# Self-attention: the order of two TensorE transposes at the end of a batch's step

**Profiler page.** One profiled execution on the slowest core, in us unless ns is written; L12 is line 12 of the kernel. 1 busy time (PEld: TensorE's weight loads), 2 busy tenths in 40 slices (PEclk: granted clock), 3 DMA queues, 4 the chain that ended last, 5 costly groups with the idle time before them and its releaser, 6 DMA issues.

```text
span 2364.8 us, 46599 instructions
## 1 busy us (share of the span) xinstructions
PE 2173.5 (92%) x19368; PEld 1819.7 (77%) x19368; DVE 1335.5 (56%) x1919; ACT 1072.7 (45%) x1842; POOL 879.9 (37%) x738
## 2 busy tenths in 40 slices
PE   6899996999889988987999999996899999999998
PEld 5799985887766667876777777774888888888887
DVE  5655545877679984436666666663544444435332
ACT  4344434333167764533555555554443334334432
POOL 1211117677524324531122111110655555555553
PEclk9999997999989999998999999999999999999999
DMA  6434425565364436641111111111644343443331
GB/s 199 138 124 133 130 82 179 201 238 206 136 203 132 142 106 239 254 147 62 41 40 50 41 50 41 39 35 58 210 132 148 121 131 118 150 132 112 109 114 45
DMA packets 107057, 293.56 MB, mean 124 GB/s; under 512 B 14424, under 2 KB 18360, under 8 KB 100216
## 3 DMA queue, kind: packets, MB, share of 16 engines
q1 hardware_dynamic: 86624, 229.63, 30.2%
q0 software_dynamic: 18720, 60.29, 7.0%
q10 hardware_dynamic: 1504, 0.68, 0.1%
HBM read 221.36 MB, written 69.18 MB: 123 GB/s over the span
## 4 chain that ended last, share of the span: by engine, by line
PE 78%; DVE 9%; ACT 7%; DMA 3%; issue 2%; POOL 1%; SPq 0%; POOLq 0%; DVEq 0%; ACTq 0%
PE ps L109 19%; PE ps L111 18%; PE ps L110 18%; PE ps L1586 4%; PE ps L1605 3%; PE ps L1623 3%; DVE f_arena L973 3%; ACT f_arena L1501 2%; PE ps L1140 2%; ACT f_arena L1088 1%; DMA f_arena<-mem_n 1%; PE ps L615 1%; DVE f_arena L969 1%; PE ps L1151 1%; DVE f_arena L965 1%
## 5 line engine op out<-in xcount | busy, mean ns | idle before, releaser
L109 PE MATMUL ps<-r_arena 128*128 128x512 f32 (+6 forms) x2410 | 905.9, 376 | 43.9 <-DVE r_arena L177 20.0
L177 POOL TENSOR_TENSOR r_arena<-f_arena,r_arena 128x512 fp32r<-128x512 f32 (+1 forms) x438 | 587.4, 1366 | 878.0 <-ACT r_arena L199 439.8
L111 PE MATMUL ps<-r_arena 128*128 128x512 f32 (+6 forms) x2410 | 884.1, 367 | 0.0
L110 PE MATMUL ps<-r_arena 128*128 128x512 f32 (+6 forms) x2410 | 883.7, 367 | 0.0
L109 PEld LDWEIGHTS ps<-r_arena 128*128 128x128 f32 (+2 forms) x2410 | 456.5, 189 | 137.4 <-issue 32.3
L111 PEld LDWEIGHTS ps<-r_arena 128*128 128x128 f32 (+2 forms) x2410 | 456.5, 189 | 65.7
L110 PEld LDWEIGHTS ps<-r_arena 128*128 128x128 f32 (+2 forms) x2410 | 457.6, 190 | 60.0
L199 ACT CAST r_arena<-f_arena 128x512 fp32r<-128x512 f32 x400 | 235.4, 620 | 169.7 <-PE ps L111 132.5
L1719 DVE TENSOR_REDUCE e_negmax<-ps 112x3 f32<-112x1125 f32 (+1 forms) x160 | 225.2, 1407 | 104.9 <-PE ps L1586 102.2
L1501 ACT ACTIVATE f_arena<-ps 125x1792 f32<-125x1792 f32 x96 | 159.9, 1666 | 98.1 <-PE ps L1608 97.7
L2003 DVE SCALAR_TENSOR_TENSOR f_arena<-f_arena,ps 128x512 f32<-128x512 f32 (+1 forms) x88 | 57.4, 652 | 235.3 <-ACT f_arena L1894 235.3
(11 more groups left out here) (199 smaller groups left out, 2682.6 us busy)
## 6 DMA issues: line engine op xcount, KB each, us to landing
f_arena<-weights SPq DMA_DIRECT2D x400, 256.0 KB, 3.0
f_arena<-rows SPq DMA_DIRECT2D x14, 1160.0 KB, 5.3
f_arena<-qk_rows SPq DMA_DIRECT2D x32, 448.0 KB, 4.0
f_arena<-mem_e SPq DMA_DIRECT2D x32, 376.0 KB, 3.1
f_arena<-mem_t SPq DMA_DIRECT2D x16, 750.0 KB, 9.8
f_arena<-mem_n SPq DMA_DIRECT2D x8, 1500.0 KB
h_rows<-f_arena SPq DMA_DIRECT2D x7, 1160.0 KB, 4.8
f_arena<-h_rows SPq DMA_DIRECT2D x7, 1160.0 KB, 5.2
```

The source lines that it names most:

```text
L109: first = pe.matmul(out, w_hi, x_hi, start=start, stop=False)
L110: pe.matmul(out, w_hi, x_lo, start=False, stop=False)
L111: return first, pe.matmul(out, w_lo, x_hi, start=False, stop=stop)
L177: return engine.tensor_tensor(out, source, high.bitcast(F32), ALU.subtract)
```

**Old kernel.**

- median of 3 runs: 2372.11 us (2365.07 to 2376.4)
- the profiled execution: 2366.64 us, its span 2364.8 us
- granted TensorE clock, mean: 0.974 of full speed
- busy over the whole span: TensorE 92%, VectorE 56%, ScalarE 45%, GpSimd 37%
- first `turn_in` to last `turn_out`: 651.7 to 884.1 us of the span

**Computes.**

```python
def sdpa(q, k, v, causal):
    scale = 1.0 / np.sqrt(q.shape[-1])
    scores = jnp.einsum('bhqd,bhkd->bhqk', q * scale, k)
    if causal:
        mask = jnp.tril(jnp.ones((q.shape[-2], k.shape[-2]), dtype=bool))
        scores = jnp.where(mask, scores, jnp.finfo(jnp.float32).min)
    p = jax.nn.softmax(scores.astype(jnp.float32), axis=-1).astype(q.dtype)
    return jnp.einsum('bhqk,bhkd->bhqd', p, v)
...
q, k = apply_rotary(q, k, position_ids, l)
ctx = sdpa(q, k, v, causal=True)
ctx = ctx.transpose(0, 2, 1, 3).reshape(b, l, H)
```

**Change tried.** In `c_pe`, `turn_out` of batch `s - 1` is issued ahead of `turn_in` of batch `s + 2`. Both functions, their waits and all other engines' lists stay as they are.

```diff
@@ -1174,10 +1174,10 @@
                     transposes(b, 3)
                     for j in range(1, QUADS):
                         context(b, j)
+                if s:
+                    turn_out(s - 1)
                 if s + 2 < BATCHES:
                     turn_in(s + 2)
-                if s:
-                    turn_out(s - 1)
```

**Effect.** Slower: a run takes 0.71% more time than it did.

The kernel takes 2389.0 us with the change (median of 5 runs, 2387.81 to 2391.23) against 2372.83 us before (5 runs). The ratio is 1.0071, with an interval of 1.0059 to 1.0083: slower by some 16 us.

A forecast was written before the change was run, and what follows sets the result against it. The prediction took TensorE to set the self-attention steps. 15 x (7.48 - 6.73) + 14 x (7.48 - 6.95) = 11.3 + 7.4 = 18.7 us more gave 2390 us, range 2381 to 2398 us.

The forecast's parts named there:

- The price of a step: Self-attention steps on TensorE: a last step's 6.66 us plus 0.82 us of turning in gives 7.48 us.
- the turn-in: TensorE's q and k transposes for the batch two ahead, put back behind the turn-out at 0.82 us.
- Two kinds of step: Self-attention: 15 steps grow from 6.73 to 7.48 us, 14 with ScalarE's weight rounding from 6.95 to 7.48 us.
- VectorE's delay: VectorE gets scores later, but its two long passes finish about when ScalarE is free; nothing added.
- the rival path: Self-attention: ScalarE's and VectorE's chain sets the pace, only some 4 us lost, 2376 us; chance within 0.5%: 0.13.

**Why the prediction held, and its one wrong size.**

The forecast was 2390 us, from 2381 to 2398; the kernel took 2389.0 us, 1.0071 times the time before. That the two lie 1 us apart is partly luck: five runs of the old kernel alone spread over 11 us, and the slowdown was forecast as 18.7 us and came out as 16.2 us by the medians, 17.45 us by the steps themselves.

**The main cause: turning out first makes TensorE wait for ScalarE's copy of the context that it has only just finished.** The q and k transposes, which need nothing late, used to run during that wait. With the wait alone, put into the old order, the kernel took 2387.83 us (1.0068 times before); with the new order alone, turning out a context whose copy is a step old, it took 2372.47 us (1.0005 times). With half of the transposes left ahead of turn-out it took 2374.61 us (1.0016 times).

**The price of a step was there to read before the change.** The last steps of the old kernel have no batch to turn in, so turn-out already stood behind a 0.65 us hole there, and the first of them lasted 6.66 us although work was missing. The forecast added the turn-in to such a step. In the changed kernel the hole has the same 0.65 us in the steps that do both turnings. It is made up of one copy and the hand-overs around it, as the timeline of all engines after the change shows:

```profile
767.75 1.09 PE L1151 MATMUL ps<-f_arena 112*32 112x112 f32 x24
...
768.91 0.53 ACT L1091 COPY f_arena<-ps 128x448 f32<-128x448 f32 x1 [0.52 <-PE ps L1151]
...
769.50 0.40 PEld L1159 LDWEIGHTS ps<-ident,f_arena 128*112 128x112 f32 x4 [0.89 <-ACT f_arena L1091]
769.50 0.65 PE L1159 MATMUL ps<-ident,f_arena 128*112 128x128 f32 x4 [0.65 <-ACT f_arena L1091]
```

The products end at 768.84, the copy runs from 768.91 to 769.44, and turn-out starts at 769.50. The Trainium skill, page "PSUM — Partial Sum Buffer", section "Engine vs sequencer instructions", says that matmuls start and complete in program order. The trace agrees: with a wait for the context copy added ahead of the turn-in, in the old order, the q and k transposes, which need nothing from that copy, started only at 857.82, at the end of the same 0.65 us.

**The wrong size was the turn-in.** The forecast took 0.82 us for it, from a step where it follows the context products, and got steps of 7.48 us. Behind turn-out it takes 0.77 us, and the steps last 7.43 us. Over 29 steps that is 29 x 0.05 = 1.5 us, about what lies between the 18.7 us forecast and the 17.45 us measured in the steps. The two turnings together cost the same in either order: 0.82 + 0.44 us before (862.04 to 863.30, where the causal mask's matmuls start), 0.49 + 0.77 us after (866.13 to 867.39). What counts is the place: whichever comes first after the products carries the 0.05 us.

**Two kinds of step lost different amounts.** In the 14 steps in which ScalarE rounds weights the step was 6.95 us, because ScalarE ended last, and only the rest of the hole counts there: 7.43 - 6.95 = 0.48 us, against 7.43 - 6.73 = 0.70 us in the other 15. A flat 0.65 us for each of the 29 steps gives 18.9 us, no worse than the forecast in the sum, but by luck: it is too little for the 15 steps and too much for the 14.

**VectorE's delay was rightly left out, though VectorE was close behind.** Before, it was even the busier engine, 196.56 of 206 us against TensorE's 191.56 (rows of the stretches below), but in the steps without rounding the chain of waits ran through TensorE and ScalarE's copies. How close it was shows in the kernel that turns out first, but a context whose copy is a step old: its first step without a batch to turn in lacks 0.77 us of TensorE's work, yet lasted 6.52 us against 6.71, and its chain of waits runs through VectorE's work alone. The hole takes the steps away from that limit: VectorE idles 0.82 us ahead of its row maxima in each of them, where it idled some 0.33 us in the rounding steps and showed no idle time in most others. So the rival path, in which the chain of ScalarE and VectorE has room to take up most of the hole, held only for the 0.22 us that the rounding steps were longer. The second pass (L1191) after the change, in the timeline of all engines, with ScalarE's copy of the k rows (L1079) and the transposes of the probabilities (L1140):

```profile
764.51 0.54 ACT L1079 COPY f_arena<-ps 128x448 f32<-128x448 f32 x1
...
765.16 0.98 PE L1140 MATMUL ps<-ident,f_arena 112*112 112x112 f32 x8
765.29 2.02 DVE L1186 TENSOR_REDUCE c_max<-ps 112x16 f32<-112x1792 f32 x1 [0.82 <-PE ps L1129]
...
767.35 2.02 DVE L1191 TENSOR_TENSOR f_arena<-ps,c_max 112x1792 f32<-112x1792 f32 x1
```

The pass ends at 769.37 and the context copy at 769.44, so the exponential, which starts at 769.41, has both at about the same time. A slightly later exponential would still have had room: in this step ScalarE's copy of the k rows, which follows the exponential, ended at 765.05, and the transposes started at 765.16 without a wait, right behind the scores.

**The clock played no part.** TensorE's granted clock over these steps was full speed, its 2.4 GHz level, before and after (stretch, its length, busy us and count of PE, PEld, DVE, ACT and POOL, granted clock, DMA share, GB/s):

```profile
671.00:877.00 206.00, 191.56 (x2875) 140.56 (x2873) 196.56 (x183) 159.18 (x254) 80.36 (x74) 1.00 0.45 136
```

```profile
671.00:896.00 225.00, 194.19 (x2903) 141.33 (x2900) 198.08 (x183) 160.73 (x255) 80.11 (x74) 1.00 0.42 127
```

TensorE's busy time rose by 2.6 us while the stretch grew by 19 us: the time is idle time, not slower work.

**What to carry to other kernels.**

When an engine's list has one piece of work that waits for another engine's answer and one that waits for nothing late, the second belongs between the question and the wait; moved behind, it cost here the whole wait of 0.65 us in the steps that this engine sets. The first and last steps of a pipelined loop, where part of the work is missing, can show in the old trace what a new order will cost; they can also show which engine comes next, here VectorE, 0.2 us behind TensorE. Price steps apart when different engines end them: the same hole costs less where another engine already left a gap.

**What had not been expected of the hardware.**

The steps became more even. Before, they lasted 6.71 to 6.95 us, the longest those with ScalarE's rounding; after, the exponentials are 7.43 or 7.44 us apart in all 29. And the transposes of the first turning after the context products take 0.05 us more than those of the second, whichever it is. The runs don't show why.
